# An audio tower on one core: the split of two normalised tensors turned by DMA instead of TensorE, in three DMAs of 1024 columns a clip, with the order of work rewritten

## The chip, the cores and the metric

The kernel runs on one core of a Trainium2 chip. The metric is the device time of one execution in microseconds (us), lower is better.

## What is computed

For each of 32 clips of 40000 samples, 250 tokens of 192 channels are made and sent through six stages. Cut to what matters:

```
frames = x[:, idx] * window                      # 250 frames of 100 samples, hop 160
power  = |rfft(frames)|^2
h0 = log(power @ mel + 1e-6) @ dct @ w_proj + b  # tokens, 192 channels
y0 = layernorm(h0); h1 = h0 + attention(first 64 tokens over the others) in y0, projected
y1 = layernorm(h1)
h2 = h1 + sum over the 2 best of 8 experts of weight * (y1 @ expert_w[e] + expert_b[e])
        # weights from softmax(y1 @ router_w + router_b)
y2 = layernorm(h2); xn = y2 normalised over the whole clip
h3 = h2 + softmax(xn Wq (xn Wk)^T) (xn Wv)
y3 = layernorm(h3)
out = h3 + prob * (gelu(y3 @ w1[e] + b1[e]) @ w2[e] + b2[e])   # e = the best of 8
        # prob from softmax(y3 @ switch + switch_b)
```

## The kernel before

Tokens lie as 2 halves of 125 partitions. The loop over `j` runs 38 steps; in step `j` stage S works on clip `j - STAGES[S]`: A and L (frames, spectrum, embedding) on clip j, B (first attention) on j-1, C and X (router, experts) on j-2, N (clip norm) on j-3, D (second attention) on j-4, E (switch, hidden units) on j-5, O (output) on j-6. So one clip leaves per step. The step is written out by hand once for each engine, and the text's order is the engine's order: SP (all DMAs), GpSimd (layernorm's power -1/2 and small things), ScalarE, TensorE, VectorE. Semaphores tie them; a wait holds up everything behind it on its engine. Most of VectorE's and GpSimd's small chains count on one semaphore of their own (`ve_own`, `po_own`).

The matmuls of the experts (X), the router (C), the switch and the hidden units (E) and of the second attention (D) run in float16 with each operand split in a high and a low part, five passes each (`passes`, line 750). They need the token tensor turned, with the 192 channels on partitions:

- y1 and y3: TensorE turns the float32 tensor (`split_transposes`, line 779, four matmuls against the identity) into `bank_c` or `bank_e`; ScalarE copies the high part and its last 64 channels out (`y1_s`, `y1_g`, lines 570 and 571; `y3_s`, `y3_g`, lines 612 and 613); VectorE subtracts to get the low part (`low_parts`, line 1060, two instructions of 250 columns).
- xn: ScalarE and VectorE make high and low parts in token order (`xn_tok`, lines 629 and 1226), and SP turns them by two DMAs of 384 columns each, one for each half of the tokens (line 389).

The router's scores are ten matmuls of 8 columns into `bank_c`, ahead of the experts' matmuls (`experts`, line 796) of 384 columns, each for one half of the tokens and two of the eight experts, in `bank_x`. VectorE adds them, weighted, to the running h2 (`combine`, line 1086). The one-hot of the best expert (`hot`, line 1244) is float32, turned by TensorE at line 967; ScalarE makes from it a row of y3's operand (the mask, line 657), for which the hidden units' matmuls wait.

Of the kernel before, what the change touches and what calls it, by code (L numbers as in the profile page):

```python
# [82 lines left out]
STAGES = {"A": 0, "L": 0, "B": 1, "C": 2, "X": 2, "N": 3, "D": 4, "E": 5, "O": 6}  # L83
# [3 lines left out]
def tower(nc, x, dft, ident, iota, mel_w, dct_w, embed_w, attn_w, router_w, expert_w, wq, wk, wv,  # L87
# [4 lines left out]
    with ExitStack() as ctx:  # L92
# [23 lines left out]
        router_f = sb("router_f", [128, 2, EXPERTS])  # L116
        router_h = sb("router_h", [128, 4, EXPERTS], F16)
        expert_f = sb("expert_f", [128, 2, EXPERTS * C])
        expert_h = sb("expert_h", [128, 4, EXPERTS * C], F16)
# [48 lines left out]
        y1_s = [sb(f"y1_s{i}", [128, 3, TOKENS], F16) for i in range(2)]  # L168
        y1_g = [sb(f"y1_g{i}", [128, TOKENS], F16) for i in range(2)]
# [16 lines left out]
        y2_var = sb("y2_var", [T, 2])  # L186
        clip_var_eps = sb("clip_var_eps", [128, 1])
# [3 lines left out]
        xn_tok = sb("xn_tok", [128, 2, 2 * C], F16)  # L191
        xn_t = [sb(f"xn_t{i}", [128, 2, 3, 128], F16) for i in range(2)]
# [14 lines left out]
        y3_s = sb("y3_s", [128, 3, TOKENS], F16)  # L207
        y3_g = sb("y3_g", [128, TOKENS], F16)
# [7 lines left out]
        hot = sb("hot", [T, 2, KM])  # L216
# [19 lines left out]
        def halves(bank, rows, n):  # L236
# [10 lines left out]
        s_embed = sem("s_embed")  # L247
        s_xn = [sem(f"s_xn{i}") for i in range(2)]
# [5 lines left out]
        pe_y1t, pe_router, pe_expert = (sem(n) for n in ("pe_y1t", "pe_router", "pe_expert"))  # L254
        pe_clip, pe_qk, pe_values, pe_scores_d, pe_probs_t, pe_mix_d = (
            sem(n) for n in ("pe_clip", "pe_qk", "pe_values", "pe_scores_d", "pe_probs_t", "pe_mix_d"))
        pe_y3t, pe_switch, pe_hot_t, pe_hidden, pe_out = (
            sem(n) for n in ("pe_y3t", "pe_switch", "pe_hot_t", "pe_hidden", "pe_out"))

        ac_frame_t, ac_power, ac_log, ac_y0t, ac_probs_b, ac_y1g, ac_top_exp = (  # L260
            sem(n) for n in ("ac_frame_t", "ac_power", "ac_log", "ac_y0t", "ac_probs_b", "ac_y1g", "ac_top_exp"))
        ac_y2, ac_xn, ac_qk, ac_values, ac_probs_d, ac_probs_t = (
            sem(n) for n in ("ac_y2", "ac_xn", "ac_qk", "ac_values", "ac_probs_d", "ac_probs_t"))
        ac_h0, ac_y0, ac_y3g, ac_route_exp, ac_mask, ac_hot_t, ac_gelu = (
            sem(n) for n in ("ac_h0", "ac_y0", "ac_y3g", "ac_route_exp", "ac_mask", "ac_hot_t", "ac_gelu"))
# [10 lines left out]
        ve_own = sem("ve_own")  # L276
# [3 lines left out]
        po_h1, po_h3, po_y2_var, po_clip_rdev, po_units, po_own = (  # L280
# [19 lines left out]
        def settled(eng):  # L300


            eng.nop(nofuse=True)

        def before(counts, j):

            if isinstance(j, int):
                return sum(n * min(max(j - STAGES[s], 0), CLIPS) for s, n in counts.items())
# [1106 lines left out]
```

## Time and profile before

| | |
|---|---|
| runs | 814.80, 814.71, 813.44 us; median 814.71 |
| profiled execution: own time, span | 813.94 us, 812.10 us |
| busy | TensorE 749.6, weight loads 666.6, VectorE 692.0, ScalarE 548.7, GpSimd 316.1 us |
| granted clock of TensorE, mean | 0.978 of full speed |
| DMA engines' time, main queue | 9.7% of 16 engines' span |

The busy times are the page's, over the span of 812.1 us; weight loads overlap matmuls. The page's forty slices show TensorE at 9 tenths or more from the fourth slice of 20 us or so up to the last four, and VectorE at 8 or 9 in the same stretch.

### The profile page before, as it was taken

How to read it: one execution, taken by the hardware profiler on the slowest of the kernel's cores; microseconds unless marked ns; L12 is line 12 of the kernel's file. 1: busy time of each engine (PE TensorE's matmuls, PEld its weight loads, DVE VectorE, ACT ScalarE, POOL GpSimd, SP SyncE). 2: the span in 40 equal slices, each digit the busy share in tenths (PEclk: the TensorE clock that was granted, in tenths of full speed). 3: DMA queues.
4: the chain of work that ended last, by engine and by line, in shares of the span. 5: the costliest groups of instructions: out<-in, count | busy, mean ns of one | idle time of the engine just before them, and what ended most of it. 6: DMA issues, size and time to landing. Idle time of an engine off the chain costs nothing. (4 is left out here: it accounts for less than half of the span.)

```text
span 812.1 us, 19035 instructions
## 1 busy us (share of the span) xinstructions
PE 749.6 (92%) x6292; PEld 666.6 (82%) x6292; DVE 692.0 (85%) x2719; ACT 548.7 (68%) x1340; POOL 316.1 (39%) x664
## 2 busy tenths in 40 slices
PE   4888899999999999999999999999999999998865
PEld 2676798888888888888888988888888888887753
DVE  3588999999999999989999999999999999998541
ACT  4446577777677776776777777776777777756653
POOL 3124344434333444334334444343344443432311
PEclk9789999999999999999999999999999999999996
DMA  6000011011110010011100110111100101000000
GB/s 168 6 0 16 17 25 25 17 25 25 26 25 19 18 26 20 21 27 25 25 21 16 25 25 17 26 26 25 24 17 20 27 16 25 21 20 21 20 14 15
DMA packets 46038, 19.98 MB, mean 25 GB/s; under 512 B 35890, under 2 KB 45482, under 8 KB 45940
## 3 DMA queue, kind: packets, MB, share of 16 engines
q1 hardware_dynamic: 45940, 18.77, 9.7%
q8 instruction: 50, 0.82, 0.4%
q14 instruction: 48, 0.39, 0.2%
HBM read 6.32 MB, written 6.14 MB: 15 GB/s over the span
## 5 line engine op out<-in xcount | busy, mean ns | idle before, releaser
L766 PE MATMUL bank_x<-expert_h,y_s 128*125 128x384 f16 x1024 | 212.4, 329 | 5.2 <-DVE h L1100 5.2
L424 POOL TENSOR_SCALAR var_eps<-moments 125x2 f32<-125x2 f32 x128 | 30.3, 237 | 376.9 <-issue 307.1
L766 PEld LDWEIGHTS bank_x<-expert_h,y_s 128*125 128x125 f16 x1024 | 132.6, 137 | 31.6 <-DVE h L1100 11.4
L1095 DVE SCALAR_TENSOR_TENSOR h<-bank_x,mix_w,h 125x192 f32<-125x192 f32 x256 | 94.0, 407 | 3.2 <-PE bank_x L766 1.5
L428 POOL TENSOR_TENSOR rdev<-var_eps,minus_half 125x2 f32<-125x2 f32 x128 | 91.8, 717 | 10.8 <-POOL var_eps L424 0.2
L1100 DVE SCALAR_TENSOR_TENSOR h<-bank_x,mix_w,h 125x192 f32<-125x192 f32 x256 | 93.8, 408 | 0.0
L1069 DVE BATCH_NORM_STATS2 stats<-h 125x6 f32<-125x192 f32 x256 | 79.4, 352 | 6.4 <-ACT h L637 2.1
L766 PE MATMUL bank_x<-expert_h,y_g 97*125 97x384 f16 x256 | 84.5, 330 | 0.0
L773 PE MATMUL bank_c<-y_s,w_h 128*128 128x250 f16 x512 | 75.8, 278 | 3.2 <-ACT units_h L672 2.1
L773 PEld LDWEIGHTS bank_c<-y_s,w_h 128*128 128x128 f16 x512 | 50.9, 104 | 12.7 <-ACT units_h L672 3.1
L1082 DVE TENSOR_SCALAR y<-h,moments,rdev 125x192 f32<-125x192 f32 x128 | 50.6, 436 | 5.1 <-POOL rdev L428 4.1
L851 PE MATMUL bank_e<-w_h,units_h 128*125 128x192 f16 x256 | 48.8, 250 | 1.2 <-ACT units_h L690 1.2
L852 PE MATMUL bank_e<-w_l,units_h 128*125 128x192 f16 x256 | 48.3, 248 | 0.0
L1076 DVE BATCH_NORM_AGGREGATE moments<-stats 125x2 f32<-125x6 f32 x256 | 31.8, 165 | 17.6 <-DVE stats L1069 1.0
L495 POOL TENSOR_TENSOR units_l<-units,units_h 128x500 f16<-128x500 f32 x32 | 36.4, 1137 | 23.3 <-ACT units_h L672 23.3
L690 ACT ACTIVATE units<-bank_c 128x500 f32<-128x500 f32 x32 | 18.8, 587 | 37.7 <-PE bank_c L773 37.7
L499 POOL TENSOR_TENSOR units_l<-units,units_h 128x500 f16<-128x500 f32 x32 | 38.6, 1207 | 11.6 <-ACT units_h L690 11.6
L637 ACT ACTIVATE h<-bank_a 125x384 f32<-125x384 f32 x32 | 15.7, 490 | 40.2 <-PE bank_a L951 40.2
L695 ACT ACT_TABLE_LOAD x33 | 42.3, 1283 | 0.6
L646 ACT ACTIVATE probs_d<-bank_d,neg_max 125x250 f32<-125x250 f32 x64 | 29.4, 464 | 18.3 <-DVE neg_max L1220 18.3
L664 ACT ACT_TABLE_LOAD x32 | 41.1, 1283 | 0.6
L766 PEld LDWEIGHTS bank_x<-expert_h,y_g 97*125 97x125 f16 x256 | 35.1, 137 | 7.0
(218 smaller groups left out, 2235.5 us busy)
## 6 DMA issues: line engine op xcount, KB each, us to landing
out<-out_sb SPq DMA_DIRECT2D x32, 187.5 KB
frame_sb<-in_x SPq DMA_DIRECT2D x32, 97.7 KB
xn_t<-xn_tok SPq DMA_TRANSPOSE x64, 2.4
expert_f<-in_expert_w SPq DMA_DIRECT2D x1, 768.0 KB
expert_f<-in_expert_w SPq DMA_DIRECT2D x1, 576.0 KB
w_sb<-in_w SPq DMA_DIRECT2D x1, 384.0 KB
w_f<-in_w SPq DMA_DIRECT2D x1, 256.0 KB
wv_f<-in_wv SPq DMA_DIRECT2D x1, 192.0 KB, 7.5
```

The source lines that it names most:

```text
L428: pool.tensor_tensor(rdev[k][:, :], var_eps[k][:, :], minus_half[0:T, :], ALU.pow).then_inc(po_rdev[k], 1)
L499: pool.tensor_tensor(units_l[:, 2:4, :], units[:, 2:4, :], units_h[:, 2:4, :], ALU.subtract).then_inc(po_units, 1)
L664: act.preload_act_table(ACT.Gelu)
L695: act.preload_act_table_set("natural_log_exp_and_others")
L766: last = pe.matmul(out_ap, a_, w_, start=(n == 0), stop=(n == len(five) - 1))
L773: last = pe.matmul(out_ap, w_, a_, start=(n == 0), stop=(n == len(five) - 1))
L851: pe.matmul(out_ap, units_h[:, u, half(t)], w2_h[:, u, :], start=(u == 0), stop=False)
L852: pe.matmul(out_ap, units_h[:, u, half(t)], w2_l[:, u, :], start=False, stop=False)
L1069: dve.bn_stats(stats[k][:, t, :], src[:, t, :]).then_inc(ve_own, 1)
L1082: last = dve.tensor_scalar(dst[:, t, 0:C], src[:, t, :], moments[k][:, t, 0:1], rdev[k][:, t:t + 1], ALU.subtract, ALU.mult)
L1095: dve.scalar_tensor_tensor(h2[xp][:, t, :], bank_x[t][0:T, 0:C], mix_w[xp][:, t, 2 * pair:2 * pair + 1], so_far[:, t, :], ALU.mult, ALU.ad ...
L1100: dve.scalar_tensor_tensor(h2[xp][:, t, :], bank_x[t][0:T, C:2 * C], mix_w[xp][:, t, 2 * pair + 1:2 * pair + 2], h2[xp][:, t, :], ALU.mult ...
```

## The change

It does the following.

1. **Turning.** y1 and y3 are now split in token order like xn: ScalarE writes the high part and its tail in float16 (`high_tokens`), VectorE the low part in one subtraction of 384 elements (`low_tokens`), both in a tile of 512 columns for each half of the tokens; one column of ones in the tile gives the biases. SP turns the whole tile, both halves, by one DMA of 1024 columns (`to_features`), for xn too: three DMAs a clip. `split_transposes` and `low_parts` are gone.
2. **Router.** Its weights stand behind the experts' as 8 more columns; the first pair's matmuls have 392 columns, and VectorE takes the maximum from `bank_x`. The pairs of experts are taken in the order 3, 0, 1, 2.
3. **Order.** The step is rewritten on all engines. Parts of a stage that came late in a step now stand at the start of the next (`shifted`, names with `_late`), in front of the other stages. VectorE's two-instruction chains are taken apart, with other work between (`bn` and `aggregate` for `statistics`, `combine_first` and `combine_second` for `combine`). Each chain has a semaphore of its own.
4. **Small.** The one-hot and its identity are float16; the clip's statistic is added up by GpSimd, one matmul instead of two, in `bank_d2`; frames are loaded one step ahead, and frames and output go by two DMAs of 112 and 13 rows each.

The core of the diff:

```diff
+            def to_features(tok, feat, landed):
+
+                sp.dma_start_transpose(feat[:, :, :, :].rearrange("p t n k -> p (t n) k"),
+                                       tok[:, :, :].rearrange("p t k -> p (t k)")).then_inc(landed, 16)
+
+            def load_frames(f):
+
+                for p in (slice(0, EVEN), slice(EVEN, T)):
+                    sp.dma_start(frame_sb[f % 2][p, :, :], frames[f][p, :, 0:FRAME]).then_inc(s_frames[f % 2], 16)
...
+                if n_late is not None:
+
+                    sp.wait_ge(ac_xn, n_late + 1)
+                    sp.wait_ge(ve_xn, n_late + 1)
...
+                    to_features(xn_tok, xn_t[n_late % 2], s_xn[n_late % 2])
...
+                if b_late is not None:
+
+                    sp.wait_ge(ac_y1, b_late + 1)
+                    sp.wait_ge(ve_y1s, b_late + 1)
...
+                    to_features(y1_tok, y1_t[b_late % 2], s_y1[b_late % 2])
                 if e is not None:
 
-                    sp.wait_ge(ve_out, e + 1)
...
+                    sp.wait_ge(ac_y3, e + 1)
+                    sp.wait_ge(ve_y3s, e + 1)
...
+                    to_features(y3_tok, y3_t[e % 2], s_y3[e % 2])
...
-                    for t in range(2):
-                        sp.dma_start_transpose(xn_t[n % 2][:, t, :, :], xn_tok[:, t, :]).then_inc(s_xn[n % 2], 16)
```

```diff
+            def high_tokens(y, tok, landed, b):
+
+                if old(b, 1):
+
+                    act.wait_ge(landed[(b - 1) % 2], 16 * ((b - 1) // 2 + 1))
+                act.activation(tok[0:T, :, HIGH:HIGH + C], y[:, :, :], ACT.Copy)
+                return act.activation(tok[0:T, :, TAIL:HIGH], y[:, :, KA:C], ACT.Copy)
...
-                    act.activation(y1_s[cp][:, 0:2, :], halves(bank_c, 128, TOKENS), ACT.Copy)
-                    act.activation(y1_g[cp][0:KB, :], bank_c[KB:128, TOKENS:2 * TOKENS],
-                                   ACT.Copy).then_inc(ac_y1g, 1)
...
-            def low_parts(bank, parts):
-
-                dve.tensor_tensor(parts[:, 2, :], bank[:, 0:TOKENS], parts[:, 0, :], ALU.subtract)
-                return dve.tensor_tensor(parts[0:KB, 1, :], bank[KB:128, TOKENS:2 * TOKENS],
-                                         parts[KB:128, 1, :], ALU.subtract)
...
+            def low_tokens(y, tok):
+
+                return dve.tensor_tensor(tok[0:T, :, LOW:C], y[:, :, :], tok[0:T, :, HIGH:HIGH + C], ALU.subtract)
...
+                at = ORDER[pair] * PAIR
+                cols = slice(at, at + PAIR + (EXPERTS if pair == 0 else 0))
+                token_major(bank_x[g % 2][0:T, 0:cols.stop - cols.start], y1_t[x_ % 2], expert_h,
+                            cols, t).then_inc(pe_expert, 1)
```

**How the order moves.** First TensorE before, at the router and the turning of y3 (`bank_c` holds the router's scores, `ident_sb` is the identity):

```order
L766 MATMUL bank_c<-router_h,y_s 125x8 [waits ve_y1s]
L766 MATMUL bank_c<-router_h,y_s 125x8 x3
L766 MATMUL bank_c<-router_h,y_g 125x8
L766 MATMUL bank_c<-router_h,y_s 125x8 x4
L766 MATMUL bank_c<-router_h,y_g 125x8
L782 MATMUL bank_e<-ident_sb,y 128x125 [waits ve_out,ve_y3]
L782 MATMUL bank_e<-ident_sb,y 128x125
L784 MATMUL bank_e<-ident_sb,y 128x125 x2
L766 MATMUL bank_x<-expert_h,y_s 125x384 [waits ve_combined]
L766 MATMUL bank_x<-expert_h,y_s 125x384 x3
```

TensorE with the change, from the end of the second attention's scores over the switch to the next step's first pieces:

```order
L1015 MATMUL bank_d<-xn_t,qk_tl 125x250
L804 MATMUL bank_e<-switch_h,y_t 125x8 [waits ve_out,s_y30]
L804 MATMUL bank_e<-switch_h,y_t 125x8 x9
L804 MATMUL bank_d<-wv_h,xn_t 125x192 [waits ve_clip_var]
L804 MATMUL bank_d<-wv_h,xn_t 125x192 x9
L1043 MATMUL bank_b<-attn_sb,mix_b 128x192 [waits ve_mix_b]
L1043 MATMUL bank_b<-attn_sb,mix_b 128x192
L858 MATMUL bank_e<-ident_h,hot 105x125 [waits ve_hot]
L858 MATMUL bank_e<-ident_h,hot 105x125
L866 MATMUL bank_d<-ident_sb,probs_d 125x125 [waits ac_probs_d]
L866 MATMUL bank_d<-ident_sb,probs_d 125x125 x3
```

The router's ten small matmuls and the turning of y3 are gone. The switch matmuls wait for `s_y3`, the landing of y3's turning DMA, and behind them stand the values and the projection; the turning of the one-hot, now from float16, opens the next step.

Then VectorE with the change, from y3's subtraction (first row, which lets SP turn it) on towards the switch's maximum, the search for the best expert of the last stage:

```order
L1074 TENSOR_TENSOR y_tok<-y,y_tok 125x2x192 [waits ac_y3]
L1116 SCALAR_TENSOR_TENSOR h_0<-bank_x,mix_w,h_0 125x192 [waits ve_pair] x2
L1189 TENSOR_TENSOR log_s<-log_mel,log_s 40x250 [waits ac_log]
L1194 RECIPROCAL route_prob<-route_scaled 125x2 [waits ve_scaled]
L1078 BN_STATS stats<-h_0 125x6 [waits ve_combined]
L1078 BN_STATS stats<-h_0 125x6
L1088 BN_AGGR moments<-stats 125x2 [waits ve_bn2,po_y2_var]
L1088 BN_AGGR moments<-stats 125x2
L1209 SCALAR_TENSOR_TENSOR out_sb<-bank_e,route_prob,h_1 125x192 [waits s_stored1,pe_out,ve_prob]
L1209 SCALAR_TENSOR_TENSOR out_sb<-bank_e,route_prob,h_1 125x192
L1218 MAX top<-bank_x 125x8 [waits pe_expert] x2
L1222 TENSOR_SCALAR neg_top<-top 125x2 [waits ve_top_found]
```

Behind the last row stand the router's indices, the mixing of stage B, the first of the router's weights and the row maxima of the second attention, then the switch's maximum; before, y3's two subtractions from `bank_e` stood where nothing of this lay between them and the switch but one combining, the row maxima and xn's two subtractions.

SP before, one step, and then with the change, one step:

```order
L389 DMA_TRANSPOSE xn_t<-xn_tok 128x3x128 [waits pe_values,ve_xn,ac_xn]
L389 DMA_TRANSPOSE xn_t<-xn_tok 128x3x128
L363 DMA frame_sb<-in_x 125x2x100 [waits pe_frames]
L380 DMA out<-out_sb 125x2x192 [waits ve_out]
L389 DMA_TRANSPOSE xn_t<-xn_tok 128x3x128 [waits pe_values,ve_xn,ac_xn]
```

```order
L372 DMA_TRANSPOSE xn_t<-xn_tok 128x8x128 [waits pe_values,ve_xn,ac_xn]
L378 DMA frame_sb<-in_x 112x2x100 [waits pe_frames]
L378 DMA frame_sb<-in_x 13x2x100
L372 DMA_TRANSPOSE y_t<-y_tok 128x8x128 [waits pe_expert,ve_y1s,ac_y1]
L372 DMA_TRANSPOSE y_t<-y_tok 128x8x128 [waits pe_hidden,ac_mask,ve_y3s,ac_y3]
L430 DMA out<-out_sb 112x2x192 [waits ve_out]
L430 DMA out<-out_sb 13x2x192
L372 DMA_TRANSPOSE xn_t<-xn_tok 128x8x128 [waits pe_values,ve_xn,ac_xn]
```

SP has y3's turning DMA last but for the output. It starts when y3's two parts are there, and the next step's begin with xn.

## Rows read from the trace of the kernel before

**Rows 1.** Timeline of SP, one steady step; start us, us, what, count
```profile
400.11 2.48 SPq L389 DMA_TRANSPOSE xn_t<-xn_tok  x2
...
423.12 2.48 SPq L389 DMA_TRANSPOSE xn_t<-xn_tok  x2
```

**Rows 2.** Stretches: us, busy PE, PEld, DVE, ACT, POOL, then PEclk, DMA, GB/s
```profile
400.11:423.12 23.01, 22.41 (x199) 20.32 (x197) 21.13 (x86) 16.75 (x42) 9.74 (x20) 1.00 0.10 23
...
760.00:812.10 52.10, 34.18 (x253) 27.02 (x251) 17.36 (x73) 25.27 (x54) 9.99 (x13) 0.78 0.06 16
```

**Rows 3.** Tile xn_t: issue ns min/median/max, starts; us to landing
```profile
L389 SPq DMA_TRANSPOSE xn_t<-xn_tok x64: 1179/1246/1886, 60.0 to 762.2; - x64
...
DMA to landing us min/median/max: 2.3/2.4/4.2
```

**Rows 4.** Timeline of TensorE, the same step; start us, us, what
```profile
401.05 0.46 PE L967 MATMUL bank_e<-ident_sb,hot 125*105 125x125 f32 x2 [0.60 <-DVE hot L1248]
401.35 0.81 PE L766 MATMUL bank_x<-expert_h,y_s 128*125 128x384 f16 x4
...
402.17 0.50 PE L978 MATMUL bank_a<-y_var,token_mean 125*128 125x1 f32 x4
402.53 0.59 PE L773 MATMUL bank_c<-y_s,w_h 128*128 128x250 f16 x4
...
416.06 0.34 PE L766 MATMUL bank_c<-router_h,y_s 128*125 128x8 f16 x4
...
416.61 0.41 PE L782 MATMUL bank_e<-ident_sb,y 125*128 125x125 f32 x2
...
417.07 0.81 PE L766 MATMUL bank_x<-expert_h,y_s 128*125 128x384 f16 x4
...
420.50 0.40 PE L766 MATMUL bank_e<-switch_h,y_s 128*125 128x8 f16 x4
...
421.10 0.28 PE L949 MATMUL bank_a<-embed_h,log_s 104*125 104x192 f16 x1
```

**Rows 5.** Timeline of VectorE, the same step; start us, us, what
```profile
400.92 0.16 DVE L1255 RECIPROCAL rsum_b<-bank_b 128x1 f32<-128x1 f32 x1
...
401.79 0.62 DVE L1069 BATCH_NORM_STATS2 stats<-h 125x6 f32<-125x192 f32 x2
...
411.41 0.73 DVE L1100 SCALAR_TENSOR_TENSOR h<-bank_x,mix_w,h 125x192 f32<-125x192 f32 x2
412.18 0.62 DVE L1069 BATCH_NORM_STATS2 stats<-h 125x6 f32<-125x192 f32 x2
...
413.09 0.38 DVE L1062 TENSOR_TENSOR y_s<-bank_c,y_s 128x250 f16<-128x250 f32 x1
...
413.94 0.67 DVE L1082 TENSOR_SCALAR y<-h,moments,rdev 125x192 f32<-125x192 f32 x2
...
414.96 0.74 DVE L1148 SCALAR_TENSOR_TENSOR out_sb<-bank_e,route_prob,h 125x192 f32<-125x192 f32 x2
416.03 0.56 DVE L1155 TENSOR_TENSOR log_s<-log_mel,log_s 40x250 f16<-40x250 f32 x1 [0.33 <-ACT log_s L595]
416.86 0.25 DVE L1162 MAX8 top<-bank_c 125x8 f32<-125x8 f32 x2 [0.26 <-PE bank_c L766]
...
417.74 0.19 DVE L1172 TENSOR_TENSOR pick_hot<-iota_sb,top_at 125x32 f32<-125x32 f32 x1
...
421.79 0.73 DVE L1220 TENSOR_REDUCE neg_max<-bank_d 125x1 f32<-125x250 f32 x2
422.44 0.41 DVE L1226 TENSOR_TENSOR xn_tok<-y,xn_tok 125x256 f16<-125x256 f32 x1
422.77 0.28 DVE L1228 TENSOR_TENSOR xn_tok<-y,xn_tok 125x128 f16<-125x128 f32 x1
422.97 0.17 DVE L1235 MAX8 best<-bank_e 125x8 f32<-125x8 f32 x1
```

**Rows 6.** VectorE by line: count, busy us, mean ns, idle us before
```profile
L1076 DVE BATCH_NORM_AGGREGATE moments<-stats 125x2 f32<-125x6 f32 x256 | 31.8, 165 | 17.6 <-DVE stats L1069 1.0 <-issue 0.2
```

More of the change, by code:

```diff
@@ L818, in step @@
                     pe.wait_ge(s_folded, 2)
+                if e_late is not None:
+                    pe.wait_ge(ve_hot, e_late + 1)
+                    for t in range(2):
+                        last = pe.matmul(bank_e[0:KM, t * T:(t + 1) * T], hot[:, t, :], ident_h[0:T, 0:T],
+                                         start=True, stop=True)
+                    last.then_inc(pe_hot_t, 1)
+                if d_late is not None:
+                    pe.wait_ge(ac_probs_d, 2 * d_late + 2)
+                    for k in range(2):
+                        for t in range(2):
+                            last = pe.transpose(bank_d[0:T, k * TOKENS + t * T:k * TOKENS + (t + 1) * T],
+                                                probs_d[:, t, k * T:(k + 1) * T], ident_sb[0:T, 0:T])
+                    last.then_inc(pe_probs_t, 1)
                 if a is not None:
-                    half_count = (a // 2 + 1) * 16 if isinstance(a, int) else (a + (2 - par)) * 8
-                    pe.wait_ge(s_frames[par], half_count)
+                    pe.wait_ge(s_frames[par], 32 * (a // 2 + 1))
                     if old(a, 1):
                         pe.wait_ge(ac_h0, a)
-                    if n is not None and old(n, 1):
-                        pe.wait_ge(ve_clip_var, n)
                     for t in range(2):
@@ L910, in step @@
                 if x_ is not None:
+                    pe.wait_ge(s_y1[x_ % 2], 16 * (x_ // 2 + 1))
                     experts(x_, xp, 0)
                     experts(x_, xp, 1)
+                if l is not None:
+                    if l == 0:
+                        pe.wait_ge(s_embed, 1)
+                    pe.wait_ge(ve_log, l + 1)
+                    for t in range(2):
+                        pe.matmul(halves(bank_a, T, C)[:, t, :], log_s[:, half(t)], embed_h[:, 0, :],
+                                  start=True, stop=False)
+                        last = pe.matmul(halves(bank_a, T, C)[:, t, :], log_s[:, half(t)],
+                                         embed_h[:, 1, :], start=False, stop=True)
+                    last.then_inc(pe_embed, 1)
@@ L1084, in normalize, with combine_first @@
                 return last
[L1086 removed]
+            def combine_first(x_, xp, pair):
                 so_far = h2[xp] if pair else h1[xp]
@@ L1292, in step @@
                                       ALU.add).then_inc(ve_h1, 1)
+                if b is not None:
                     dve.wait_ge(ve_h1, b + 1)
-                    statistics(1, h1[bp], b, own)
-                    own = own + 2
+                    for t in range(2):
+                        bn(1, h1[bp], t)
                 if d is not None:
```

806 lines of the change are left out of this document (395 added, 411 removed).

## The prediction

> **What bounds the kernel now.** I read first the stretch view of one steady step. The loop gives one clip per step, and two clips' turning DMAs start 23.01 us apart [rows 1]. In that stretch TensorE is busy 22.41 us and VectorE 21.13, ScalarE 16.75, GpSimd 9.74, all at the full clock [rows 2]. So TensorE sets the step, with 0.60 us idle, and VectorE is next, only 1.3 us less busy. The tile view says the turning DMAs go out from 60.0 to 762.2 us, the second of each pair 1.2 us behind the first [rows 3]: 31 intervals in 701 us, 22.6 on average, since a few steps at both ends lack stages. I count 28 full steps and 10 short ones. The last 52 us are a chain at a mean clock of 0.78 with TensorE busy 34.18 of them [rows 2].
>
> Then the timelines, to price each piece by the distance from one start to the next: busy times of neighbouring groups overlap, and would overstate what goes.
>
> **TensorE, per step.** Four pieces go or shrink. The float32 turning of y3 (4 transposes) holds the engine from 416.61 to 417.07, 0.46 us, and that of y1 is the same pattern: 0.92. The router's ten matmuls of 8 columns hold it from 416.06 to 416.61, 0.55 [rows 4]; they become 8 more columns in ten matmuls that are there anyway (384 columns took about 0.16 us each, so 0.03 in all). The clip statistic's two matmuls take 0.36 (402.17 to 402.53), of which one goes: 0.18. The one-hot's turning takes 0.30 (401.05 to 401.35) in float32 and is now float16: between 0 and 0.3, I take 0.15. Sum 0.92 + 0.55 + 0.18 + 0.15 - 0.03 = 1.77, so 22.41 becomes 20.6 us.
>
> **VectorE, per step.** Gone are the two subtractions that split y1 from PSUM, 413.09 to 413.94, 0.85 us, the same pair for y3, 0.85, and the two for xn, 422.44 to 422.97, 0.53 [rows 5]: 2.23. Added are three subtractions of 384 elements from SBUF. The trace has 256 elements at 0.33 us and 128 at 0.20 to the next start, so 0.13 per 128 and 0.46 for 384: 1.38. VectorE goes from 21.13 to 20.28, and is level with TensorE. So most of TensorE's 1.8 us cannot be cashed in unless VectorE also waits less. It idles 1.88 us per step now. Each aggregate waits about 0.14 us for its statistics (17.6 us over 128 pairs [rows 6]), and the new order puts other work into three of the four gaps (0.41 us), as into the chain that weighs the router. If it kept all its idle time the step would be 22.2 us; if only the waits of instructions on the one just before stayed, some 0.6, it would be 20.9. I take **21.3**, nearer the lower end since the longest named waits are the ones filled: 1.7 us less than now.
>
> **ScalarE and GpSimd.** ScalarE loses the copies of turned y1 and y3 and gains as many copies of the unturned ones; with 6.3 us free in 23 that costs nothing as long as order holds. The cover there is thin at one place: the mask of the expert stage now follows the late part of the one-hot, and TensorE has only two short pieces, the turning of probabilities and of frames, in front of the matmuls that wait for it. Without that cover it would cost a few tenths, which is inside the 1.0 us of idle time I left. GpSimd gains one addition, about 0.2 us, off the path.
>
> **The turning DMAs.** This is the unknown. SP issued 2 of 384 columns per clip; it now issues 3 of 1024, each of eight 128-column blocks instead of three. One of three blocks takes SP 1.18 to 1.25 us and lands a median 2.4 us after its issue began, 4.2 at worst [rows 3]. If nothing grew with size a turn would take 2.4 us; if all grew, 8/3 of that, 6.4. An issue of 0.4 us per block gives 3.3, and the 1.15 us behind it must grow by some data time: I take **4.9**, because both issue and data go through the same blocks in turn. For SP three issues are 10 us and four plain DMAs under 2 us in a step of 21: not the bound. But the queue is in order, and each turn has a reader with a place:
> - xn: turned at the start of the next step, read by TensorE some 5 us later and by VectorE (qk_tl) much later. Covered.
> - y1: between its subtraction and the first use of the router's result VectorE has the first four pieces of the next item, 3.0 us, three more halves of combining at 0.65 to 0.77, y3's normalising 0.6 and its subtraction 0.46: at least 6.1 us. Turn 4.9 plus one expert group 0.8 (417.07 [rows 4]) and hand-overs 0.3 are 6.0: just covered, with another subtraction of 500 columns, which I don't count, to spare.
> - y3: the tight one. Between y3's subtraction and the search for the best expert VectorE has: second half of a combining with its gap 0.77 (411.41 to 412.18), the mel subtraction 0.56, statistics and aggregate 0.91 (412.18 to 413.09), output 0.74, maximum to index 0.88 (416.86 to 417.74), the mixing 0.87 (400.92 to 401.79), row maxima 0.65 (421.79 to 422.44), three little ones 0.3: 5.7 us [rows 5]. The way through the DMA is turn + ten switch matmuls 0.60 (420.50 to 421.10 [rows 4]) + hand-overs 0.2. So a turn of up to 4.9 us is free, and every us above that lengthens each step by one us. What is late then is the one-hot, behind it the mask, and all of the next step.
>
> The Trainium skill ("VectorE: DVE Perf Modes", The three transpose paths and Rules for kernel authors) speaks against this: it gives 390 ns for a 128x128 bf16 transpose on TensorE and 1309 ns through the DMA crossbar, and advises TensorE where PSUM will do. By that figure as a price per block, an estimate, a turn would be 10.5 us. The trace does not agree with it as a price per block: three blocks landed in 2.4 us, 0.8 each.
>
> **Other edits.** Frames and output are stored by two DMAs (112 and 13 rows) instead of one and frames a step earlier: both were issued far ahead of their readers (the output's store is waited for two steps later), nothing on the path. If that cover went, it would be one issue of 0.3 to 0.5 us on SP before y1's turn, which is issued only after a longer wait for VectorE.
>
> **The ends.** Once per kernel a clip's way is longer by y1's and y3's turn, 4.9 in place of about 2.5 for TensorE, ScalarE and VectorE, and by 4.9 instead of 3.6 for xn: 6.1 in the fill and about 4 in the drain. The ten short steps save some 0.8 each. Net +2.
>
> **Sum.** Against the profiled execution's own 813.94 us (span 812.10; the median of the runs is 814.71, 0.1% above): 813.94 - 28 x 1.7 + 2 = **768**. A measurement of this kernel can tell about 0.2%, 1.6 us, from no change.
>
> **The rivals.**
> 1. *The turn outlasts its cover* (slower). Place: SP's third turn, read by the switch matmuls. It decides from 4.9 us on, and cancels the whole gain at 4.9 + 1.7 = 6.6. The upper bound of a mere scaling, 6.4, is just short of that: +42 us, 810. For it: turns of three blocks took up to 4.2 us at worst, and eight blocks at the mean of 2.4 and 4.2 per three would be 8.8, 3.9 over the cover: 768 + 28 x 3.9 = 877. Against it: the median of all 64 is at 2.4. Chance of slower than before in this way: 0.20. The rule named above belongs here: by its 10.5 us, an estimate, the step would be 26.9 us and the time 925.
> 2. *The two engines do not dovetail*. VectorE keeps its idle 1.88 us, since the chains between engines are as long as before and both are now near 96% full: 22.2 us a step, 813.94 - 22 + 2 = 794. For it: VectorE waits are spread over many small ones. Chance 0.20.
> 3. *The turn is quick and the order works*: 20.7 us a step, TensorE the bound again, 813.94 - 64 + 0 = 750. Needs a turn near 3.5 us. Chance 0.10.
> 4. *Not what it says*. The order of instructions shows the transposes, the router's matmuls and four subtractions gone, so only a balance of 1 and the savings gives no change: 0.02.
>
> **The numbers.** My forecast (755 to 781 by itself, a step of 20.9 to 21.8) has 0.48, the others 0.20, 0.20, 0.10, 0.02. Faster: 0.48 + 0.20 + 0.10 = 0.78. Slower: 0.20. From 745 to 812 leaves out most of the slower case and little else.
>
> **What would show it.** In the new profile a steady step of 21.3 us with TensorE busy 20.6 and VectorE 20.3; a turn with an issue near 3.3 us that lands 4.9 after its start; waits of TensorE on the y3 turn below 0.5 us a step. The forecast is wrong if the switch matmuls wait for the DMA by a us or more in every step, if VectorE's idle time stays near 1.9, or if its 384-element subtraction takes far over 0.5 us.

## The result and the profile after

The changed kernel takes **769.11 us** (median of 4 runs, 768.32 to 771.6) beside 814.63 for the kernel before on the same chip (813.44 to 814.8): ratio 0.9449, 95% interval 0.9425 to 0.9474. The forecast was 768. The profiled execution took 768.55 us, with a span of 766.8.

The head of the page of the changed kernel (busy us, share of the span, instructions), the share of the DMA queue that carries the turns, and the granted clock in 40 slices:

```profile
span 766.8 us, 17881 instructions
...
PE 707.2 (92%) x5652; PEld 604.3 (79%) x5652; DVE 655.9 (86%) x2616; ACT 517.0 (67%) x1339; POOL 319.9 (42%) x695
...
PEclk9998999999999999999999999999999999999985
...
q1 hardware_dynamic: 122228, 37.65, 23.4%
```

Stretch view: one steady step from xn's turn to the next one, and the last stretch (length, busy PE, PEld, DVE, ACT, POOL, then clock, DMA share, GB/s):

```profile
404.44:425.58 21.14, 21.04 (x178) 18.33 (x177) 20.03 (x82) 15.72 (x42) 9.77 (x21) 1.00 0.25 53
715.00:766.80 51.80, 30.25 (x226) 23.98 (x226) 15.04 (x59) 23.46 (x49) 9.94 (x13) 0.76 0.12 27
```

A step went from 23.01 us [rows 2] to 21.14. TensorE's idle time in it went from 0.60 to 0.10 us, VectorE's from 1.88 to 1.11.

SP's timeline of the same step shows the three turns (two issues with a wait between them stand in one row), and the views of the two tiles (issue ns min/median/max, first and last start; then us from the start of the issue to landing) show what they cost:

```profile
404.44 1.23 SPq L372 DMA_TRANSPOSE xn_t<-xn_tok  x1
405.72 1.06 SPq L378 DMA_DIRECT2D frame_sb<-in_x  x2
411.85 5.10 SPq L372 DMA_TRANSPOSE y_t<-y_tok  x2
418.51 0.81 SPq L430 DMA_DIRECT2D out<-out_sb  x2
425.57 1.23 SPq L372 DMA_TRANSPOSE xn_t<-xn_tok  x1
```

```profile
L372 SPq DMA_TRANSPOSE xn_t<-xn_tok x32: 1232/1232/2113, 67.9 to 715.4; - x32
...
DMA to landing us min/median/max: 2.7/2.7/3.4
```

```profile
L372 SPq DMA_TRANSPOSE y_t<-y_tok x64: 1232/1233/2097, 37.3 to 744.3; - x64
...
DMA to landing us min/median/max: 2.7/3.0/4.7
```

Against three blocks at 1.25 us of issue and 2.4 to landing [rows 3], eight blocks take SP the same 1.23 us and land in 2.7 to 3.0. In this step y3's turn was issued at 415.7 and took 3.0, so it landed at 418.7; its reader, the ten switch matmuls, starts at 420.47 (below), 1.7 us later. In the waits view the matmuls on y3's turn wait for it three times in all, none of them in the steady steps.

TensorE's timeline in the second half of the step:

```profile
411.71 1.08 PE L960 MATMUL bank_b<-y_t 96*125 96x64 f32 x8
412.87 1.84 PE L804 MATMUL bank_x<-expert_h,y_t 128*125 128x384 f16 x10
...
420.47 0.69 PE L804 MATMUL bank_e<-switch_h,y_t 128*125 128x8 f16 x10
...
421.88 0.84 PE L1043 MATMUL bank_b<-attn_sb,mix_b 128*128 128x192 f32 x4
422.70 0.32 PE L858 MATMUL bank_e<-ident_h,hot 125*105 125x125 f16 x2
...
423.34 0.38 PE L875 MATMUL bank_a<-ident_sb,frame_sb 125*100 125x125 f32 x2
423.75 1.25 PE L811 MATMUL bank_c<-y_t,w_h 128*128 128x250 f16 x10
```

VectorE's timeline, and under it GpSimd's at the same place:

```profile
408.14 0.74 DVE L1360 SCALAR_TENSOR_TENSOR h<-bank_d,rsum_d,h 125x192 f32<-125x192 f32 x2
408.80 1.62 DVE L1094 TENSOR_SCALAR y<-h,moments,rdev 125x192 f32<-125x192 f32 x2
410.35 0.60 DVE L1078 BATCH_NORM_STATS2 stats<-h 125x6 f32<-125x192 f32 x2
...
411.25 0.53 DVE L1074 TENSOR_TENSOR y_tok<-y,y_tok 125x384 f16<-125x384 f32 x1
411.69 0.16 DVE L1162 RECIPROCAL clip_rvar<-clip_var_eps 128x1 f32<-128x1 f32 x1
...
413.12 0.66 DVE L1094 TENSOR_SCALAR y<-h,moments,rdev 125x192 f32<-125x192 f32 x2
```

```profile
408.07 1.14 POOL L499 TENSOR_TENSOR units_l<-units,units_h 128x500 f16<-128x500 f32 x1
409.16 1.15 POOL L503 TENSOR_TENSOR units_l<-units,units_h 128x500 f16<-128x500 f32 x1
```

Here is the one surprise. The same pair of normalisings takes 0.66 us for y3 and 1.62 for y1. During y1's, GpSimd runs its two subtractions of the expert units' low halves. The kernel before shows the same overlap in a smaller size: y1's pair takes 0.90 us beside GpSimd's first subtraction, y3's 0.67 [rows 5].

```profile
408.08 0.90 DVE L1082 TENSOR_SCALAR y<-h,moments,rdev 125x192 f32<-125x192 f32 x2
```

```profile
407.44 1.14 POOL L495 TENSOR_TENSOR units_l<-units,units_h 128x500 f16<-128x500 f32 x1
```

TensorE's experts at 412.87 need a combining behind it on VectorE. They start 1.16 us after the scores at 411.71 (whose work is 0.82, as the later run e4 shows), 0.34 of it a wait.

### The profile page after: what moved, and what is told of

Its sections match the earlier page's. It is cut to its first block, busy times and chain, and to the rows that moved or that the text cites. A ratio compares the mean times of both kernels' runs of the same rounds, so it can differ in the third digit from the quotient of the medians.

```text
span 766.8 us, 17881 instructions
## 1 busy us (share of the span) xinstructions
PE 707.2 (92%) x5652; PEld 604.3 (79%) x5652; DVE 655.9 (86%) x2616; ACT 517.0 (67%) x1339; POOL 319.9 (42%) x695
## 4 chain that ended last, share of the span: by engine, by line
PE 69%; DVE 20%; issue 5%; ACT 3%; DMA 1%; POOL 1%; DVEq 0%; ACTq 0%; POOLq 0%; SPq 0%
PE bank_x L804 22%; PE bank_c L811 11%; DVE y L1094 5%; PE bank_d L1015 4%; DVE h L1107 3%; PE bank_b L1003 3%; PE bank_d L804 3%; DVE h L1360 3%; PE bank_e L974 3%; PE bank_e L975 3%; PE bank_e L979 3%; PE bank_b L1043 2%; DVE stats L1078 2%; DVE h L1116 2%; PE bank_e L804 2%
## 5 line engine op out<-in xcount | busy, mean ns | idle before, releaser
L804 PE MATMUL bank_x<-expert_h,y_t 128*125 128x384 f16 (+3 forms) x1280 | 238.0, 333 | 14.0 <-DVE h L1116 10.8
L804 PEld LDWEIGHTS bank_x<-expert_h,y_t 128*125 128x125 f16 (+1 forms) x1280 | 170.8, 139 | 51.2 <-DVE h L1116 15.0
L465 POOL TENSOR_SCALAR var_eps<-moments 125x2 f32<-125x2 f32 x128 | 35.9, 280 | 353.2 <-issue 254.5
L811 PE MATMUL bank_c<-y_t,w_h 128*128 128x250 f16 (+1 forms) x640 | 84.2, 280 | 5.8 <-ACT units_h L738 3.7
L811 PEld LDWEIGHTS bank_c<-y_t,w_h 128*128 128x128 f16 (+1 forms) x640 | 59.0, 100 | 28.1 <-ACT units_h L738 11.9
L1094 DVE TENSOR_SCALAR y<-h,moments,rdev 125x192 f32<-125x192 f32 x128 | 70.0, 588 | 3.2 <-POOL rdev L471 3.2
L574 ACT ACTIVATE y_tok<-y 125x384 f16<-125x384 f32 x64 | 33.3, 520 | 34.6 <-DVE y L1094 34.6
L811 PE MATMUL bank_d<-xn_t,qk_h 128*128 128x250 f16 x320 | 39.7, 271 | 0.0
L960 PEld LDWEIGHTS bank_b<-y_t 96*125 96x125 f32 x256 | 31.9, 197 | 7.1 <-ACT y_t L641 5.6
L960 PE MATMUL bank_b<-y_t 96*125 96x64 f32 x256 | 36.2, 287 | 1.4 <-ACT y_t L641 1.4
```

The lines of the kernel that those rows point to most:

```text
L804: last = pe.matmul(out_ap, a_, w_, start=(n == 0), stop=(n == len(five) - 1))
L811: last = pe.matmul(out_ap, w_, a_, start=(n == 0), stop=(n == len(five) - 1))
L960: last = pe.matmul(bank_b[0:T, t * QUERIES:(t + 1) * QUERIES], y0_t[:, k, t * T:(t + 1) * T], y0_t[:, k, 0:QUERIES], start=(k == 0), stop= ...
L1094: last = dve.tensor_scalar(dst[:, t, 0:C], src[:, t, :], moments[k][:, t, 0:1], rdev[k][:, t:t + 1], ALU.subtract, ALU.mult)
```

## The experiments

Two theories at first. **A**: TensorE's own work sets the step. **B**: VectorE's serial list does, slowed at y1's normalising. A third, **C**, is the landing of the turning DMA, the point on which the forecast saw the largest risk. Times are medians; e1 to e8 start from the changed kernel.

**e1, more work on TensorE.**

```diff
+                    for n_ in range(8):
+                        pe.transpose(bank_e[0:T, 0:T], ident_sb[0:T, 0:T], ident_sb[0:T, 0:T])
                     for t in range(2):
                         out_ap = halves(bank_e, T, C)[:, t, :]
```

> The changed kernel with eight idle float32 turnings of the identity (into bank_e, overwritten at once) ahead of the output's matmuls in each step: at 0.105 us each, as the four of y3 took 0.42 to 0.46, some 0.85 us of TensorE's time per step. Theory A, TensorE's own work sets the step of 21.14 us (it is 99.4% busy in the steady stretch): the step grows by all of it, 0.85 x 28 = 24 us, to about 793. Theory B, a chain through VectorE (y1's normalising, 1.6 us beside GpSimd's subtractions, the combining, the next experts' matmuls) sets it and TensorE only looks busy: the added work is absorbed in part, under 0.4 us a step, at most 780. Theory C, the landing of a turning DMA sets it: nothing is added, 769.

Measured 796.01 us (0.9764 of before, 0.9749 to 0.9779), 26.9 above the changed kernel and near theory A's 793. The step is 22.05 us, 0.9 longer; from the last experts in front of the output to the next ones it is 4.71 us instead of 3.84, so 0.87 was added.

**e2, less work on TensorE**: the eight matmuls of the units' low halves are left out of the output layer.

```diff
-                        for u in range(4):
-                            pe.matmul(out_ap, units_l[:, u, half(t)], w2_h[:, u, :], start=False, stop=False)
```

> The changed kernel without the eight matmuls a step that multiply the low part of the hidden units (this part of the output stage is left out). TensorE has 8 x 0.083 = 0.66 us less per step. Theory A (TensorE's work sets the step): 0.66 x 28 = 18 us less, about 750. Theory B (a chain through VectorE sets it): less than half of that comes back, 760 or more, and TensorE's wait for VectorE in front of the last pair of experts grows from the 0.34 us seen. Theory C (a turning DMA's landing): 769.

Measured 757.33 us (0.9296, 0.9281 to 0.9310). That lies between theory A's 750 and B's 760. The step is 20.81: from the last experts in front of the output to the next ones TensorE now takes 3.24 us instead of 3.84, 0.60 less (the 0.66 expected was an estimate), and only 0.34 comes back. The rest goes to a wait for the one-hot, 1.15 us from the projection to the one-hot's turning instead of 0.82; the wait in front of the last experts did not grow, as theory B had it. VectorE is busy 96.4% of the stretch from 300 to 400 us. Adding costs in full, removing gives little more than half: a second limit lay 0.3 us beneath the first.

**e3, GpSimd's subtractions shrunk** from 500 columns to 2 (the low halves of the other units are zero).

```diff
-                    pool.tensor_tensor(units_l[:, 0:2, :], units[:, 0:2, :],
-                                       units_h[:, 0:2, :], ALU.subtract)
+                    pool.tensor_tensor(units_l[:, 0:2, 0:1], units[:, 0:2, 0:1],
+                                       units_h[:, 0:2, 0:1], ALU.subtract)
...
```

> The changed kernel with GpSimd's two subtractions of the hidden units cut from 500 columns to 2 (the low part of the hidden units is left out but for that). Theory B: y1's normalising on VectorE takes 1.62 us for its two instructions because it reads SBUF while GpSimd subtracts (408.07 to 410.3 us in the profile after, y1 at 408.80 to 410.42); without that it takes 0.66 as y3's does, VectorE is 0.9 us earlier, the wait of 0.34 us in front of the last experts goes, and the step shrinks by 0.2 to 0.35: 759 to 763. If TensorE's work alone sets the step (A), y1's normalising still shrinks, but the time stays within 2 us of 769. If the normalising does not shrink, the cause is not GpSimd.

Measured 757.55 us (0.9303, 0.9285 to 0.9321), step 20.73, with TensorE's and VectorE's instructions unchanged; the normalisings have a mean of 378 ns instead of 588. It is 1.5 us under the range of theory B, and theory A alone is out.

**e4, the same subtractions moved, nothing left out**: the first stands between GpSimd's work for two layernorms, the second behind its clip statistic.

```diff
-                    pool.wait_ge(ac_gelu, 2 * e_late + 1)
-                    pool.tensor_tensor(units_l[:, 0:2, :], units[:, 0:2, :],
...
-                    pool.wait_ge(ac_gelu, 2 * e_late + 2)
-                    pool.tensor_tensor(units_l[:, 2:4, :], units[:, 2:4, :],
...
                                    ALU.mult).then_inc(po_clip_rdev, 1)
+                if e_late is not None:
+                    pool.wait_ge(ac_gelu, 2 * e_late + 2)
+                    pool.tensor_tensor(units_l[:, 2:4, :], units[:, 2:4, :],
...
                     one_pass_layernorm(0, l)
+                if e is not None:
...
+                    pool.wait_ge(ac_gelu, 2 * e + 1)
+                    pool.tensor_tensor(units_l[:, 0:2, :], units[:, 0:2, :],
...
```

> The changed kernel with GpSimd's order alone altered: the first subtraction of the hidden units stands between the two layernorms of the first attention's stage (GpSimd is idle there, 405.9 to 407.1), the second behind the clip's statistic (idle from 413.9), so neither lies beside y1's normalising. All work is kept. Theory B: y1's normalising falls to about 0.7 us, the step by 0.2 to 0.35 us, 759 to 763 us; a risk is that the output's matmuls, which want the second subtraction at about 415.2, wait a few tenths. Theory A: 767 to 771.

Measured **754.84 us** (753.49 to 755.07, 5 runs; 0.9259, 0.9247 to 0.9272), faster than both kernels by more than their spread, and 4 us under the expected range. VectorE by line (count, busy us, mean ns, idle us before), first of the changed kernel:

```profile
L1094 DVE TENSOR_SCALAR y<-h,moments,rdev 125x192 f32<-125x192 f32 x128 | 70.0, 588 | 3.2 <-POOL rdev L471 3.2
```

then of e4:

```profile
L1094 DVE TENSOR_SCALAR y<-h,moments,rdev 125x192 f32<-125x192 f32 x128 | 43.7, 384 | 3.2 <-POOL rdev L471 3.2
```

and e4's stretch view and TensorE's timeline at the scores:

```profile
300.00:400.00 100.00, 99.82 (x851) 88.00 (x850) 92.04 (x393) 75.63 (x199) 47.22 (x103) 1.00 0.26 53
```

```profile
405.66 0.98 PE L960 MATMUL bank_b<-y_t 96*125 96x64 f32 x8
406.48 1.80 PE L804 MATMUL bank_x<-expert_h,y_t 128*125 128x384 f16 x10
```

The normalising is back at 384 ns, the scores are followed at once (0.82 us), and the step is 20.75 us. e3 and e4 agree, though only e3 makes GpSimd's work small: it is the overlap with VectorE that cost, not GpSimd's time. The 0.40 us of a step come to 11 of the 14.3 us; the rest lies outside the steady steps.

**e5, two DMAs of 512 columns a turn**, six a clip.

```diff
-                sp.dma_start_transpose(feat[:, :, :, :].rearrange("p t n k -> p (t n) k"),
-                                       tok[:, :, :].rearrange("p t k -> p (t k)")).then_inc(landed, 16)
+                for t in range(2):
+                    sp.dma_start_transpose(feat[:, t, :, :], tok[:, t, :]).then_inc(landed, 16)
...
```

> The changed kernel with each turn as two DMAs of 512 columns, one for each half: six a clip. In the profile after, one DMA of 1024 columns took SP 1.23 us to issue, one of 384 took 1.18 to 1.25 before: the issue does not grow with the columns. So two cost SP 2.5 us, and the second half lands some 4.0 us after the first issue begins instead of 3.05. TensorE reaches the switch matmuls 1.75 us after y3's turn landed (418.72 to 420.47), so that is hidden: 769 within 3 us. If the number of turning DMAs bounds the step by itself (rival: SP or the DMA path), 780 or more.

Measured 777.63 us (0.9533, 0.9510 to 0.9556). That misses the expected 769 within 3 us. Of 26 full steps 17 stay at 21.2 us, three take 21.3 to 21.5 and six 22.0 to 22.5. The expectation had looked at y3's cover only. TensorE's router experts read y1's turn, and in e5 they wait for it seven times, 7.2 us in all, against once, 1.1 us, in the changed kernel. In the longest step:

```profile
529.93 1.88 PE L804 MATMUL bank_x<-expert_h,y_t 128*125 128x392 f16 x10 [1.29 <-DMA y_t<-y_tok]
```

A DMA of four blocks:

```profile
L373 SPq DMA_TRANSPOSE y_t<-y_tok x128: 1188/1262/2351, 37.3 to 756.0; - x128
...
DMA to landing us min/median/max: 2.3/2.4/5.1
```

So three, four and eight blocks all take SP about 1.23 us; bringing both halves at once is worth 8.5 us by the medians, 7 by the ratios.

**e6 and e7, two and three blank turns of 1024 columns ahead of y3's**, so that it lands later.

```diff
+                    for n_ in range(2):
+                        if old(e, 2):
+                            sp.wait_ge(s_more[n_][e % 2], 16 * (e // 2))
+                        sp.dma_start_transpose(turned[n_][e % 2][:, :, :], blank[:, :]).then_inc(s_more[n_][e % 2], 16)
                     to_features(y3_tok, y3_t[e % 2], s_y3[e % 2])
```

> The changed kernel with two more turning DMAs of 1024 columns of blanks (into tiles nobody reads) issued ahead of y3's in each step: y3's turn lands 2 x 1.28 = 2.56 us later. If the turn is hidden behind 1.75 us of TensorE's other work, the step grows by 0.8 us, 0.8 x 28 = 22: about 791. If the cover is longer than the profile's timeline shows (the chain re-forms elsewhere), 770 to 780; if the landing already bounded the step, 2.56 x 28 = 72: 840.

> The same with three more: y3's turn lands 3.84 us later, 2.1 over its cover: 2.1 x 28 = 59, about 828, and 1.28 us a step (36 us) above the run with two, since past the cover every us of the turn is a us of the step. If the difference between the two runs is less than half of that, the cover gives way gradually and the prediction's rule of one for one is wrong.

Measured 821.29 us for e6 (1.0094 of before, 1.0071 to 1.0117) and 904.12 for e7 (1.1125, 1.1055 to 1.1194). Waits view of e6 (us in total, times, longest), and one of its stretches:

```profile
PE bank_e L812 <- DMA y_t<-y_tok: 58.3, 32, 9.1
```

```profile
340.00:390.00 50.00, 46.88 (x380) 41.27 (x378) 43.80 (x174) 34.44 (x89) 21.97 (x46) 0.97 0.36 66
```

The same two of e7:

```profile
PE bank_e L812 <- DMA y_t<-y_tok: 100.3, 32, 10.7
```

```profile
300.00:400.00 100.00, 88.66 (x698) 78.91 (x697) 79.49 (x323) 63.03 (x163) 39.35 (x84) 0.93 0.39 76
```

The quickest steps of e6 are 22.0 us, 0.9 above the changed kernel's, so past the cover the landing counts, as the prediction had it. The extra turns delay y3's by 2 x 1.28 us and its landing grew from 3.0 to 3.2: 5.8 us of way against a cover of 4.8. But many steps took 23 us, and in e7 the median step is 25.5. Both expectations were missed, by 30 and 76 us.

A part of what they left out stands in the clock: it falls from 1.00 to 0.97 and 0.93 in these stretches, with spells at the lower of its two levels, 0.5 of full speed (1.2 GHz). They come where TensorE had waited for the DMA in every step, and the changed kernel's steady steps have none. First the 26 full steps of e6, then those of e7, and a spell of e7:

```profile
110.50:698.10 587.60, 550.22 (x4576) 483.60 (x4575) 523.47 (x2107) 412.04 (x1067) 254.52 (x547) 0.99 0.38 72
```

```profile
109.80:770.20 660.40, 589.06 (x4589) 525.04 (x4588) 522.71 (x2107) 413.91 (x1068) 255.64 (x547) 0.92 0.39 75
...
386.00:388.00 2.00, 2.00 (x11) 1.85 (x10) 2.00 (x8) 1.05 (x3) 0.57 (x2) 0.50 0.00 0
```

The clock that is missing bounds what it can have cost, if all work were TensorE's. In e6 that is 0.01 of 588 us, about 6, where the 26 steps are 14 us longer than 26 times 22.05; the eight steps with a spell in them or right before them hold 10 of these 14. Others are long at the full clock, with y3's turn late (404.4 to 427.3 us: 22.93 us, its issue 2.10 instead of 1.33, TensorE's wait 1.92 instead of 1.04). In e7 it is 0.08 of 660 us, about 53, where the steps are 56 us longer than 26 times 21.15 + 2.1. So the clock can be nearly all of the excess of e7's full steps and less than half of e6's. The rest of the two misses lies at the two ends. No run holds the clock still with the longer queue, so these are bounds and not shares.

**e8, statistics side by side again** for layernorms 0, 1 and 3 (the order of before).

```diff
                     bn(0, h0[lp], 0)
+                    bn(0, h0[lp], 1)
+                    aggregate(0, l)
...
-                    bn(0, h0[lp], 1)
...
-                    aggregate(0, l)
```

> The changed kernel with VectorE's statistics and aggregates side by side again in three of four places (no work changed), as in the kernel before: each aggregate then waits 0.13 us more for its statistics. The prediction counted this order as 0.41 us a step, 11 us: about 780. Theory A (TensorE's work sets the step, VectorE has 1.1 us to spare): 767 to 771. Theory B (the chain through y1's normalising and the combining to the last experts feeds back): the two gaps that lie in that chain, some 0.27 us a step, show: 774 to 779.

Measured 773.82 us (0.9503, 0.9484 to 0.9523): the new order is worth 4.7 us, and the step is 21.24, 0.1 longer. Two waits of TensorE change places:

```profile
404.27 1.26 PE L811 MATMUL bank_c<-y_t,w_h 128*128 128x250 f16 x10
405.78 1.85 PE L804 MATMUL bank_x<-expert_h,y_t 128*125 128x384 f16 x10 [0.26 <-DVE h L1116]
...
413.78 0.99 PE L960 MATMUL bank_b<-y_t 96*125 96x64 f32 x8
414.63 1.84 PE L804 MATMUL bank_x<-expert_h,y_t 128*125 128x384 f16 x10
```

The first pair is 1.51 us apart where the changed kernel has 1.09, a new wait of 0.4. The second is 0.85 us apart instead of 1.16: y1's normalising falls later beside GpSimd's subtractions and takes 1.21 us instead of 1.62, and the wait in front of the last experts is all but gone.

The last four start from **e4**. **e9** leaves out the matmuls of e2 there.

> The kernel of e4 (GpSimd's order changed, step 20.75 us) without the eight matmuls of the units' low halves per step (0.66 us of TensorE's work; that part of the output layer is left out). In e2 the same cut from the changed kernel gave a step only 0.34 us shorter. Theory A-and-B (there VectorE's chain through y1's normalising was as near as TensorE, and here it has been shortened): now TensorE alone sets the step and nearly all of the 0.66 us is saved in 28 steps, 754.8 - 18 = 737 us, TensorE still above 98% busy. Rival (VectorE, already 92% busy, was the limit in any case and not its chain): half again, 745 us or more, VectorE above 95% busy.

Measured 746.4 us (0.9164, 0.9150 to 0.9178): the rival's time, not 737, though VectorE is busy 94.1% and not above 95. The step is 20.38, 0.37 less, again little more than half of the 0.60 taken away. TensorE's timeline shows where the other half went, to a wait for the one-hot:

```profile
409.38 0.32 PE L858 MATMUL bank_e<-ident_h,hot 125*105 125x125 f16 x2 [0.31 <-DVE hot L1283]
```

```profile
300.00:400.00 100.00, 98.20 (x828) 86.24 (x826) 94.11 (x402) 77.93 (x199) 47.83 (x104) 1.00 0.27 54
```

**e10** puts e8's edit into e4.

> The kernel of e4 with the statistics and their aggregates side by side again for three of the four layernorms (as in e8, which cost the changed kernel 4.7 us of 769.1). Theory (VectorE's chain to the last experts' combining was the limit that the adjacent order fed, and e4 has taken it off the path): the 0.41 us of VectorE's gaps per step now fall into idle time, 755 to 757 us. Rival (VectorE's filled gaps are worth the same wherever it stands): 4.7 us or more again, 759.5 us or above.

Measured 770.41 us (0.9459, 0.9446 to 0.9472): 15.6 us slower than e4, where I had expected 2 at most. The step is 21.18, and TensorE has one new wait in it:

```profile
405.22 1.26 PE L811 MATMUL bank_c<-y_t,w_h 128*128 128x250 f16 x10
406.73 1.84 PE L804 MATMUL bank_x<-expert_h,y_t 128*125 128x384 f16 x10 [0.25 <-DVE h L1116]
```

From one start to the next these are 1.51 us, against 1.10 in e4: on VectorE's timeline the combining now starts 1.66 us behind the one-hot instead of 1.04, as both statistics, the aggregate and its wait stand between. 0.41 of these 0.62 us reach the experts, which wait for the combining to free their bank. It is the wait of e8. There it stood in for the wait in front of the last experts, and the step came out at 21.24; here, with that one gone, it counts nearly whole, and the step comes out at nearly the same 21.18.

**e11** changes ScalarE's order in e4: the mask ahead of the values, the copy of the one-hot behind the first GELU pair.

```diff
+                    act.wait_ge(pe_hot_t, e + 1)
+                    act.activation(y3_t[e % 2][BIAS_H:KM, :, 3, 0:T], halves(bank_e, KM, T)[BIAS_H:KM, :, :],
...
                     act.wait_ge(pe_values, d + 1)
...
-                    act.wait_ge(pe_hot_t, e + 1)
-                    act.activation(y3_t[e % 2][BIAS_H:KM, :, 3, 0:T], halves(bank_e, KM, T)[BIAS_H:KM, :, :],
...
-                    act.activation(hot_t[:, :], bank_e[0:KM, 0:TOKENS], ACT.Copy).then_inc(ac_hot_t, 1)
...
                     last.then_inc(ac_gelu, 1)
...
+                    act.activation(hot_t[:, :], bank_e[0:KM, 0:TOKENS], ACT.Copy).then_inc(ac_hot_t, 1)
```

> The kernel of e4 with two moves in ScalarE's order: the mask of the expert stage ahead of the copy of the values (0.6 us), and the copy of the turned one-hot behind the first two GELU activations. In e4 TensorE waits 0.2 us per step for the mask and 0.3 us for the first GELU pair. Theory A (with 99.8% of a step busy, these small waits are all that is left beside TensorE's own work, and they count in full): 28 x 0.2 to 0.5 us less, 741 to 749 us. Rival (VectorE at 92% with its own chains stands as close, or the moved copies are late for their readers): within 2 us of 754.8, or slower.

Measured 764.27 us (0.9394, 0.9380 to 0.9409), 9.4 slower than e4. Theory A's 741 to 749 is missed; the rival had allowed for slower. From the turning of the frames to the hidden layer it is 0.23 us instead of 0.40, so the wait for the mask went. But two others came. From the experts to the next hidden matmuls it is 1.89 us instead of 1.69, as ScalarE now idles 0.32 us for the turned one-hot ahead of its first GELU pair. And the Fourier matmuls behind take 0.63 us in place of 0.42 to the next start, as the copy of the one-hot stands ahead of the attention's probabilities on ScalarE. The step is 21.01.

**e12** is e10 with layernorm 0's statistics behind the first combining of the step instead of ahead of it.

```diff
-                    bn(0, h0[lp], 0)
-                    bn(0, h0[lp], 1)
-                    aggregate(0, l)
...
                     combine_first(x_, xp, 0)
                     combine_second(x_, xp, 0)
+                    bn(0, h0[lp], 0)
+                    bn(0, h0[lp], 1)
+                    aggregate(0, l)
```

> The kernel of e10 (all three pairs of statistics side by side) with one of them moved: layernorm 0's statistics and aggregate stand behind the first combining of a step instead of ahead of the mixing weights that this combining needs. VectorE has the same instructions and the same adjacent gaps as in e10, so its total is the same. Theory of the place (what e10 lost is one wait, TensorE's experts behind that combining, 0.43 us a step; anywhere else VectorE has slack): back to e4's step of 20.75 us, 754 to 758 us. Rival (VectorE's total counts, wherever a gap lies): 767 to 771 us as in e10.

Measured 773.17 us (0.9477, 0.9453 to 0.9502), outside both expectations, 754 to 758 and 767 to 771. The wait of e10 is gone (experts 1.10 us behind the hidden layer), and another has come further on:

```profile
410.16 0.58 PE L904 MATMUL bank_a<-frame_t,dft_sb 100*102 100x250 f32 x2
411.09 0.30 PE L913 MATMUL bank_d<-values_h,probs_th 125*125 125x192 f16 x1 [0.35 <-DVE probs_tl L1344]
```

These are 0.93 us from start to start where e4 has 0.42; the step is 21.31. The place decides which wait it is, and here VectorE's lateness was not forgiven at the next place.

## Why the prediction held, and where it did not

**The step.** Forecast 21.3 us, measured 21.14. TensorE 20.6: the stretch view says 21.04 busy, so the sign that the prediction named does not show. With 0.7 us of waits in the step it counts short waits between matmuls as busy; by the distance from start to start three can be taken out. They are 0.34 for the combining, some 0.2 for the mask (frames to hidden layer 0.41 us, 0.23 in e11) and 0.17 for the one-hot (the projection to the next start, 421.88 to 422.70, against 0.65 us before), so about 20.4 of the 21.14 are its own, right to 0.2. VectorE 20.28 busy and 1.0 idle: measured 20.03 and 1.11. That sum is good in part by accident. It did not foresee y1's normalising beside GpSimd, 1.62 - 0.66 = 0.96 us more in the step shown; without it VectorE is busy 92% of 20.75, 19.1 us, in e4, 1.2 less than forecast. The prediction's price of 0.6 us was y3's; y1's pair took 0.90 already in the kernel before, and the mean of all was 436 ns there against 384 in e4.

No run puts the turning of y1 and y3 back on TensorE with the new order kept, so how the 1.87 us of a step divide among the four edits is not measured. The nearest are e1, where 0.87 us of TensorE's work cost 0.9, and e8.

**384 elements in 0.46 us**: 0.44 to the next start (411.25 to 411.69), busy 0.53. Right.

**The statistics' gaps.** The prediction counted 0.41 us per step for the new order, 11 us over 28 steps. e8 puts that at 4.7 us in the changed kernel, and e10 at 15.6 in e4. The size depends on what else is late: the same new wait of 0.4 us took the place of another in e8 and stood alone in e10.

**The turning DMA** was mis-sized: issue 3.3 us forecast, 1.23 measured; landing 4.9 forecast, 2.7 to 3.0 measured. The step of the prediction that failed is "an issue of 0.4 us per block": issue did not grow from three blocks to eight at all, only the data behind it, by 0.3 to 0.6 us. The 4.9 had put the turn just on the edge of its cover, while there were 1.7 us to spare. The cover of 4.9 us itself stood in size: from the issue at 415.7 to the switch matmuls at 420.47 are 4.8. But what stands in it is TensorE's own work; the prediction had counted VectorE's, 5.7 us from its subtraction to its search for the best expert, and that is 6.0 (415.56 to 421.60). Rival 1 therefore had no ground here.

**"Every us above lengthens each step by one us"** holds for e6's quickest steps and fails for its total: past the cover it was more than one for one in both runs, in part by the clock.

**The mask** had "a few tenths" of risk; it took about 0.2 (e11), though e11's way of removing it brought other waits.

**The ends and the sum.** The 31 intervals between xn's turns went from 701 to 647.5 us, -53.5 (28 full steps at 1.87 are 52.4) where the forecast had -47.6, and outside them the time grew by 8.2 us instead of 2; together -45.3 against -45.6. Two errors of 6 us cancel. The first turn of xn starts at 67.9 us instead of 60.0. In part this is a shift of the marker, as xn is now turned at the next step's start; TensorE does wait for y_t in the fill. In the trace 7.9 us of it lie ahead of the first turn and 0.3 behind the last one (51.1 and 51.4 us to the end), and the marker's shift moves time from behind to the front; how much was not measured. The forecast had 10 us more of way and 8 us back from ten short steps; the five short intervals at the two ends gave 4.6.

**The rivals.** The engines did dovetail better than rival 2 had it (21.14, not 22.2). Rival 3 had its condition, a turn of no more than 3.5 us, and the step still stood at 21.14 instead of 20.7, since VectorE's list was as near as TensorE's work. e4 shows what was missing, GpSimd's order; with it step (20.75) and time (754.8) come near rival 3's 20.7 and 750.

**The price per block.** The Trainium skill ("VectorE: DVE Perf Modes", The three transpose paths) gives 1309 ns for a 128x128 transpose through the DMA crossbar; as a price per block, an estimate, a turn would have been 10.5 us. The trace does not agree with it as a price per block: eight blocks landed in a median of 2.7 us (xn) and 3.0 us (y1 and y3), issue included.

**What my theories became.** A alone fell with e2, B alone with e1. C fell for the changed kernel with its waits view, where no steady step waits for y3's turn, and with e6, whose quickest steps grew by 0.9 us for 2.56 of delay. "After e4 TensorE alone sets the step" fell with e9 to e12. What remains: both engines' lists are threaded through each other, and where TensorE reads VectorE the slack was 0.2 to 0.3 us at the places tried (e10, e2, e9). A delay on TensorE arrived whole (e1); one on VectorE arrived in full, or by a quarter where it took the place of another wait (0.41 us of gaps: 0.43 a step in e10, 0.10 in e8). A saving on TensorE is passed on until the next place, 0.34 and 0.37 of 0.60 us.

## What to carry to other kernels

When two engines are both above 90% busy, price an edit at its next hand-over and not by the engine's total: work added to TensorE came back in full and work taken away by little more than half, and the same change of VectorE's order cost 0.1 us a step in one kernel and 0.43 in the other. Look at one operation's shortest and longest duration in the step before forecasting from its mean: here they pointed at an overlap with another engine, visible in the trace before, and another order of two instructions gave 14 us. Prefer few large turning DMAs to many small ones, price the cover of every turn and not of one only (e5), and keep the landing inside it by a margin, since past it the cost was above one for one.

## What the hardware showed that was not expected

- A turning DMA's issue on SP takes 1.18 to 1.26 us whether it carries three, four or eight blocks of 128 columns; landing goes 2.4, 2.4, 2.7 to 3.0 us.
- VectorE's normalising from SBUF to SBUF (two of 125x192, float32) takes 0.66 us elsewhere in the step and 1.62 us while GpSimd subtracts 500 columns in SBUF; GpSimd's own subtraction takes 1.14 us there and 1.14 in e4, where VectorE is at other work. VectorE's work that reads PSUM kept its time: its subtraction for `qk_tl` takes 0.73 us beside GpSimd's in e4 and 0.73 without it in the changed kernel. What the two share there no run separates.
- The clock is granted in full in the steady steps of the changed kernel; with TensorE waiting for the DMA 58.3 us in all (e6) and 100.3 (e7) stretches were at 0.97 and 0.93. The full steps as a whole were at 0.99 and 0.92.
